# Cross-attention: context rows normalised in place before they are transposed, slot scale moved into the query, scores in three PSUM banks

### Which function is being tuned?

```python
def rmsnorm(x, w): return x * rsqrt(mean(x * x, -1) + 1e-6) * w
Pn = rmsnorm(P, input_norm_w)
k_proj = Pn @ Wk.T ; v_proj = Pn @ Wv.T
for _ in range(3):
    q_proj = rmsnorm(slots, slot_norm_w) @ Wq.T
    scores = einsum('bkd,bmd->bkm', q_proj, k_proj) * D ** -0.5
    attn = softmax(scores, axis=-2)                      # over the 64 slots
    attn = attn / (sum(attn, -1) + 1e-6)                 # over the 1601 rows
    slots = gru_cell(einsum('bkm,bmd->bkd', attn, v_proj), slots, ...)
```

### What does the change do?

Once a row's mean square is known, VectorE and GpSimd multiply the context tiles by `rinv` in place, and only then does TensorE transpose them; the column for the sum becomes 1.0. The slot scale is multiplied into the query (read from PSUM straight as `RB`) before its f16 split. The scores go to three banks, one for each softmax part, and maximum, subtraction and the last part's exponentials read them there, with no pass that multiplies by `rr`. The squares of all rows are now ScalarE's, part by part, and each part has its own `rinv`. The value folds stay ahead of the update, the second one behind the last part's scores. `iw_row` is loaded from the SP queue, ahead of `const`.

```diff
-        T, Q = bank[:, 6, 0:P], bank[:, 6, P:P + C * N]
-
-        FOLD = ((bank[:, 6, :], bank[:, 7, 512 - (G - 512):]), (bank[:, 4, :], bank[:, 5, 0:G - 512]))
+        T, Q = bank[:, 6, 0:P], bank[:, 2, 256:256 + C * N]
+
+        FOLD = ((bank[:, 6, :], bank[:, 0, 512 - (G - 512):]), (bank[:, 4, :], bank[:, 5, 0:G - 512]))
         LN = bank[:, 7, 0:2]
-        HMS, RB = bank[0:N, 7, 8:9], bank[:, 7, 64:64 + N]
+        HMS, RB = bank[0:N, 6, 256:257], bank[:, 6, 320:320 + N]
...
+        SC = [bank[:, b, 0:(t1 - t0) * N].rearrange("p (t n) -> p t n", n=N) for b, (t0, t1) in zip((0, 1, 7), parts)]
...
+            sp.dma_start(iw_row[:], d["iw_row"].broadcast_to([P, D])).then_inc(in_iw, 16)
...
+            pool.memset(X[0:TAIL, MR, :, P:P + 1], 1.0).then_inc(tail_clear, 1)
+            pool.wait_ge(tail_clear, 3)
+            pool.memset(X[:, 0:MR, :, P:P + 1], 1.0).then_inc(tail_clear, 1)
...
-            pool.wait_ge(in_X[2], 32)
-            for t in range(MT - ST, MT):
-                pool.tensor_tensor(sq[:, t - MT + ST], X[:, t, :, 0:P], X[:, t, :, 0:P], ALU.mult).then_inc(sq_done, 1)
+            def normal_pair(k):
+
+                t0 = parts[k][0] + 2
+                pool.wait_ge(rinv_ready, k + 1)
+                pool.tensor_tensor(X[:, t0:t0 + 2, :, 0:P], X[:, t0:t0 + 2, :, 0:P],
+                                   rinv[:, t0:t0 + 2].unsqueeze(2).unsqueeze(3).broadcast_to([P, 2, C, P]),
+                                   ALU.mult).then_inc(xn_pool, 1)
+
             for s in range(ITERS):
                 pool.wait_ge(ms_read, s + 1)
                 pool.tensor_tensor(hr[0:N], hms[0:N], minus_half[0:N, 0:1], ALU.pow).then_inc(hr_ready, 1)
                 if s == 0:
-                    row_norms(0)
-                    row_norms(1)
-
-                t0, t1 = parts[2]
-                pool.wait_ge(rinv_ready, 2)
-                pool.wait_ge(rb_ready, s + 1)
-                pool.tensor_tensor(rr[:, t0:t1], rinv[:, t0:t1].unsqueeze(2).broadcast_to([P, t1 - t0, N]),
-                                   rb[:].unsqueeze(1).broadcast_to([P, t1 - t0, N]), ALU.mult).then_inc(rr_late, 1)
+                    for k in range(3):
+                        row_norms(k)
+                        normal_pair(k)
...
-            def high_query(s):
+            def take_query(s):
                 act.wait_ge(q_full, s + 1)
-                act.activation(q16[:, 0], Q, ACT.Copy, scale=1.0 / WS).then_inc(q_hi, 1)
-
-            def take_rb(s):
-                act.wait_ge(rb_full, s + 1)
-                act.activation(rb[:], RB, ACT.Copy).then_inc(rb_ready, 1)
+                act.activation(q_raw[:], Q, ACT.Copy, scale=1.0 / WS).then_inc(q_out, 1)
...
-                    act.wait_ge(in_X[0], 16)
+                    for k in range(2):
+                        act.wait_ge(in_X[k], 16)
+                        square_rows(*parts[k])
+                        if k == 0:
+                            take_query(s)
                     high_context(0)
-                    square_rows(0, 2)
                     high_context(1)
-                    square_rows(2, TA // 2)
-                    high_context(2)
-                high_query(s)
-                if s == 0:
-                    act.wait_ge(in_X[1], 16)
-                    square_rows(TA // 2, TA // 2 + 2)
-                    high_context(EARLY)
-                    square_rows(TA // 2 + 2, TA)
-                take_rb(s)
-                if s == 0:
                     act.wait_ge(in_X[2], 32)
-                    for g in range(EARLY + 1, len(pairs)):
+                    square_rows(*parts[2])
+                    for g in range(2, len(pairs)):
                         high_context(g)
-                        t = TA + g - EARLY - 1
-                        square_rows(t, t + 1)
                 else:
+                    take_query(s)
...
-                    ins = act.activation(e32[:, t], e32[:, t], ACT.Exp, scale=float(D) ** -0.5,
+                    ins = act.activation(e32[:, t], SC[2][:, t - TA], ACT.Exp, scale=float(D) ** -0.5,
...
-                pe.wait_ge(rb_ready, 1)
+                pe.wait_ge(shifted, 1)
...
-                pe.wait_ge(in_X[min(t0 // (TA // 2), 2)], 16 if t0 < TA else 32)
+                pe.wait_ge((xn_dve, xn_pool)[g % 2 if g < 6 else 0], (1, 1, 2, 2, 3, 3, 4)[g])
...
             def scores(s, k):
-                t0, t1 = halves[k]
+                t0, t1 = parts[k]
                 if s == 0:
-                    pe.wait_ge(XT_lo, (TA // 2, len(pairs))[k])
+                    pe.wait_ge(XT_lo, (2, 4, len(pairs))[k])
                 for passes, ready in ((HIGH, q_hi), (LOW, q_lo)):
                     pe.wait_ge(ready, s + 1)
                     for t in range(t0, t1):
-                        last = split(SC[:, t], lambda a, c: XT16[:, a, c, t * P:(t + 1) * P],
+                        last = split(SC[k][:, t - t0], lambda a, c: XT16[:, a, c, t * P:(t + 1) * P],
                                      lambda b, c: q16[:, b, c * N:(c + 1) * N], passes is HIGH and t == t0,
                                      passes is LOW and t == t1 - 1, passes)
-                        if s and k == 0 and passes is HIGH and t == SPREAD_AT:
-                            spread_scale(s)
...
                 query(s, HIGH, h16_hi)
                 if s == 0:
                     state_squares(s)
                 query(s, LOW, h16_lo)
+                if s:
+                    idle(0, 2)
+                spread_scale(s)
                 if s == 0:
-                    for g in range(EARLY, len(pairs) - 1):
+                    idle(1, 4)
+                    for g in range(4):
                         turn_context(g)
-                        idle(2, 1)
-                    spread_scale(s)
-                scores(s, 0)
-                if s == 0:
-                    turn_context(len(pairs) - 1)
+                    scores(s, 0)
+                    scores(s, 1)
+                    for g in range(4, len(pairs)):
+                        turn_context(g)
                     fold_values(0)
-                scores(s, 1)
-                if s == 0:
+                    scores(s, 2)
                     fold_values(1)
                 else:
+                    for k in range(3):
+                        scores(s, k)
                     for gate in range(3):
                         gate_of_state(s, gate)
 
-                    pe.wait_ge(sc_read, 3 * s + 3)
+                    pe.wait_ge(shifted, 2 * s + 1)
                     idle(0, 8)
...
-            def low_query(s):
+            def scale_query(s):
+                dve.wait_ge(q_out, s + 1)
+                dve.wait_ge(rb_full, s + 1)
+                dve.tensor_tensor(q32[:].rearrange("p (c n) -> p c n", c=C), q_raw[:].rearrange("p (c n) -> p c n", c=C),
+                                  RB.unsqueeze(1).broadcast_to([P, C, N]), ALU.mult).then_inc(q_done, 1)
+                dve.wait_ge(q_done, s + 1)
+                dve.tensor_copy(q16[:, 0], q32[:]).then_inc(q_hi, 1)
                 dve.wait_ge(q_hi, s + 1)
-                dve.scalar_tensor_tensor(q16[:, 1], Q, 1.0 / WS, q16[:, 0], ALU.mult, ALU.subtract).then_inc(q_lo, 1)
+                dve.tensor_tensor(q16[:, 1], q32[:], q16[:, 0], ALU.subtract).then_inc(q_lo, 1)
...
+            def normal_rows(tiles):
+
+                for t in tiles:
+                    ins = dve.tensor_scalar(X[:, t, :, 0:P], X[:, t, :, 0:P], rinv[:, t:t + 1], None, ALU.mult)
+                ins.then_inc(xn_dve, 1)
+
+            def peak(s, n):
+                t0, t1 = parts[n]
+                dve.wait_ge(sc_full, 3 * s + n + 1)
+                dve.reduce_max(mx[:, t0:t1], SC[n], AX_X).then_inc(peaked, 1)
+
+            def shift_down(s, n):
+                t0, t1 = parts[n]
+                dve.wait_ge(peaked, 3 * s + n + 1)
+                dve.tensor_tensor(e32[:, t0:t1], SC[n], bc(mx[:, t0:t1]), ALU.subtract).then_inc(shifted, 1)
...
-                def weigh(n, part):
-                    t0, t1 = part
+                def attend(n):
+                    t0, t1 = parts[n]
...
                 if s:
-                    both_norms(s)
-                dve.wait_ge(rr_done, s + 1)
-                dve.wait_ge(sc_full, 2 * s + 1)
-                read(first)
-                read(middle)
-                peak(0, first)
-                peak(1, middle)
-                shift_down(0, first)
-                if s == 0:
-                    dve.wait_ge(ssq_eps, 2)
-                    dve.wait_ge(rinv_ready, 2)
-                    row_rms()
+                    peak(s, 0)
+                    shift_down(s, 0)
+                else:
                     biases()
-                dve.wait_ge(sc_full, 2 * s + 2)
-                dve.wait_ge(rr_late, s + 1)
-                read(last)
-                total(0, first)
-                shift_down(1, middle)
-                invert(0, first)
-                peak(2, last)
-                weigh(0, first)
-
```

(162 more changed lines are left out.)

10 lines of the change are left out of this document (1 added, 9 removed).

### Where does the old version spend its time?

How to read it: one execution, slowest core, us unless ns; L and a number is a source line. 1 busy time by engine, 2 the same in 40 slices (tenths; PEclk the granted TensorE clock), 3 DMA queues, 4 the chain that set the end, 5 groups by cost and what they waited for, 6 DMA issues and landing times.

```text
span 129.7 us, 3213 instructions; the slowest of 8 cores (127.3 to 129.7 us)
## 1 busy us (share of the span) xinstructions
PE 114.9 (89%) x1314; PEld 72.4 (56%) x1314; DVE 73.1 (56%) x243; ACT 50.2 (39%) x153; POOL 22.9 (18%) x32
## 2 busy tenths in 40 slices
PE   5559869979988999889999999958889999999992
PEld 2146647647957866587663495415465332555572
DVE  0135576998756982649727426999743484233310
ACT  3002988079123594345932027072440023222220
POOL 7010345700003209340092100000000100000000
PEclk9965799999999999999999999999999999999999
DMA  4679899997999999600001998999100000000000
GB/s 40 182 149 243 220 342 360 308 328 230 334 335 330 346 307 317 234 32 0 0 5 23 322 241 264 322 302 402 77 0 0 5 0 0 0 0 5 0 0 20
DMA packets 7756, 21.48 MB, mean 166 GB/s; under 512 B 957, under 2 KB 4799, under 8 KB 6335
## 3 DMA queue, kind: packets, MB, share of 16 engines
q1 hardware_dynamic: 7311, 20.63, 50.8%
q10 hardware_dynamic: 432, 0.66, 2.5%
HBM read 21.22 MB, written 0.07 MB: 164 GB/s over the span
## 4 chain that ended last, share of the span: by engine, by line
PE 33%; issue 24%; DVE 19%; ACT 8%; DMA 7%; SPq 6%; POOL 2%; POOLq 0%; DVEq 0%
PE bank L909 11%; DMA arena<-in_ctx_tail 7%; PE bank L926 6%; SPq L296 5%; PE bank L588 4%; ACT e L482 4%; PE bank L595 2%; PE bank L917 2%; DVE e L1032 2%; PE bank L733 2%; DVE e L1042 2%; DVE mx L1037 2%; DVE rr L1023 2%; PE bank L701 1%; DVE e L1063 1%
## 5 line engine op out<-in xcount | busy, mean ns | idle before, releaser
L595 PE MATMUL bank<-idle 128*128 128x512 f16 x121 | 31.5, 394 | 3.4 <-DVE arena L1294 1.7
L595 PEld LDWEIGHTS bank<-idle 128*128 128x128 f16 x121 | 11.4, 104 | 16.3 <-issue 3.3
L733 PE MATMUL bank<-arena,e 128*64 128x129 f32 x156 | 10.6, 278 | 1.4 <-DVE e L1063 0.8
L733 PEld LDWEIGHTS bank<-arena,e 128*64 128x64 f32 x156 | 8.4, 136 | 4.1 <-DVE e L1063 4.1
L354 POOL TENSOR_TENSOR aqk<-aqk 128x1024 f16<-128x1024 f32 x4 | 8.4, 2128 | 11.9 <-DVE e L1063 11.9
L1368 DVE SCALAR_TENSOR_TENSOR arena<-arena,bank 128x256 f32<-128x256 f32 x8 | 3.4, 419 | 10.7 <-ACT arena L572 10.7
L572 ACT ACTIVATE arena<-bank 128x256 f32<-128x256 f32 x8 | 3.1, 383 | 15.4 <-PE bank L909 15.4
L588 PE MATMUL bank<-q,arena 128*128 128x64 f16 x234 | 7.9, 193 | 0.7 <-ACT q L433 0.7
L347 POOL TENSOR_TENSOR ln_r<-ln_var,minus_half 128x1 f32<-128x1 f32 x3 | 1.7, 558 | 36.4 <-DVE ln_var L968 36.4
L588 PEld LDWEIGHTS bank<-q,arena 128*128 128x128 f16 x234 | 7.2, 98 | 1.3 <-ACT q L433 1.0
L909 PE MATMUL bank<-gu_early,arena 128*64 128x512 f32 x32 | 7.3, 597 | 0.0
(11 more groups left out here) (195 smaller groups left out, 225.3 us busy)
## 6 DMA issues: line engine op xcount, KB each, us to landing
gu_early<-in_gu SPq DMA_DIRECT2D x4, 1024.0 KB, 22.9
aqk<-in_aqk SPq DMA_DIRECT2D x1, 2048.0 KB, 15.6
dn_early<-in_dn SPq DMA_DIRECT2D x4, 512.0 KB, 23.7
aqk<-in_gu SPq DMA_DIRECT2D x2, 1024.0 KB, 10.7
arena<-in_gu SPq DMA_DIRECT2D x2, 1024.0 KB, 13.8
arena<-in_ctx_main SPq DMA_DIRECT2D x3, 512.0 KB, 11.6
av<-in_av SPq DMA_DIRECT2D x1, 1024.0 KB, 17.9
wo<-in_wo SPq DMA_DIRECT2D x1, 1024.0 KB, 20.0
```

Source lines behind the costliest of these rows:

```text
L595: pe.matmul(bank[:, b, :], idle16[:, 0:P], idle16[:], start=True, stop=True)
L733: last = pe.matmul(U[c * N:(c + 1) * N], e32[:, t], X[:, t, c], start=(t == 0), stop=(t == MT - 1))
```

### What were the times without the change?

| | before |
|---|---|
| median of 3 runs | 130.84 us (130.70 to 131.29) |
| profiled execution, time | 131.49 us |
| profiled execution, span of its slowest core | 129.7 us |
| spans of the 8 cores | 127.3 to 129.7 us |
| mean granted TensorE clock of the slowest core | 0.974 |
| busy on that core: PE, VectorE, ScalarE, GpSimd | 114.9, 73.1, 50.2, 22.9 us |
| updates of the first two iterations start on TensorE at | 28.68 and 46.37 us |

### Did it help?

Run time went up by 10.1%.

| | before | after |
|---|---|---|
| median of the runs | 130.82 us | 155.27 us |
| the two runs of the changed kernel that the ratio goes by | | 144.40 and 143.88 us |
| ratio to before, from these two | 1 | 1.101, 95% interval 1.0953 to 1.1067 |
| median core's span (before: profiled execution; after: these two) | 128.6 us | 141.6 and 139.2 us |

The change makes the kernel about 13.2 us slower (10.1% of 130.82 us).

The account below looks back on a forecast made before the run. One serial chain (context, transposes and splits, scores, softmax, update, GRU, three times) was taken to set the end: 130.84 + 4.7 (first iteration) + 1.6 (later iterations) + 0.9 (clock) = 138.0 us, 80% range 134.5 to 141.5 us.

Parts of the forecast that it names:

- The prediction's first sum: First iteration, from transposes to update: the update starts later than the old 28.68 us and ends near 37.8 us; loss 4.7 us.
- The forecast chain: First iteration: squares end 21.7 us, row scale 23.5, fourth pair split 25.0, folds to 34.3, update ends near 37.8 us.
- the 3.75 us taken over: Length of the update in the first iteration, taken from the old kernel's profile: 3.75 us, ending near 37.8 us.
- the loss of 4.7 us: First iteration: update ends near 37.8 us, while VectorE took the old one's end at about 33.1 us; 4.7 us lost.
- the clock term: TensorE gaps between 19 and 25 us could lower the granted clock; 0.9 us added, an even chance of slower folds.
- The later iterations: Second and third iterations: scores wait for the slot scale, gates, fillers and update move back; 0.8 us each, 1.6 us in both.
- the 1.3 us forecast: Later iterations: scores wait for the slot scale and two VectorE steps, starting near 41.5 instead of 40.19 us.
- The rival of the forecast: Early row scales let the shorter softmax pace all three iterations, winning 0.6 us each: 129.0 us; faster by over 0.5%: 5%.

### Why the prediction missed: direction right, start of the kernel not in the sum

**The measured outcome.** The kernel went from 130.8 to about 144 us, ratio 1.101. The forecast was 138.0 us with a range up to 141.5 us: slower, as forecast, but by 13.2 us instead of 7.2 us.

**Main cause.** The row divisors must now exist before the first transpose, so that squares, power, division, transposes, splits, scores and value folds stand in one line. With row division left out altogether and the old order of squares, copies and transposes back (and the old order of loads too), the kernel took 1.0279 times the old one's time; with only the load of the norm weight's row put back in its old place it took 1.0724 times. The difference, 4.45% or 5.8 us (4.0 to 7.6 us by the intervals), is what dividing the rows ahead of the transposes costs. Of it the multiplications are the smaller piece: left out by themselves they gave back 2.0% (1.101 to 1.0809), 2.6 us. So the 13.2 us fall into 3.7 us for the moved load (1.101 to 1.0724), 5.8 us for the row division, and 3.7 us for what is left without either (1.0279: query scaling, three banks, direct reads, fillers). The forecast had nothing, 5.6 us (4.7 us and 0.9 us for the clock) and 1.6 us for them: the row division was about right, the load was missing, and the last piece was 2.1 us too small.

**The step that failed: the start.** The prediction's first sum began at the transposes and took the start of the kernel as unchanged, without a reason. But the diff also moved the norm weight's row ahead of `const` on the SP queue. `const` holds the matrix that the layer norm needs, and the first instruction that reads it went from 6.8 to 9.5 us on core 0. That edit alone, in the old kernel, cost 1.5 us (132.97 us, ratio 1.0113), and taking it out of the changed kernel gave back 3.7 us by the ratios (1.101 to 1.0724, 2.1 us at the least by the intervals). The Trainium skill, "DMA: Bandwidth & Descriptors", section "Queues, rings and completion order", says that a DMA engine takes descriptors of one queue in order and switches between queues by packets; the traces agree with the first half: `const` came 2.7 us later for a row issued ahead of it on its own queue, and the later issue, at 1.63 instead of 1.18 us, is only 0.45 us of that. With the 2.4 us by which the start grew, the forecast would have been 140.4 us, inside its own range but still short of 144 us; with the 3.7 us by the ratios, 141.7 us.

**The first iteration: the chain was right, its reference was not.** The forecast chain (squares, divisors, division, transposes, folds, update) was laid on the times of the old kernel's core 7, where the first state is there at 12.59 us. Core 0 of the changed kernel starts at 13.80 us, 1.2 us later:

| end of | forecast, plus 1.2 us | measured, core 0 |
|---|---|---|
| last part's squares | 22.9 us | 23.9 us |
| its divisors | 24.7 us | 25.4 us |
| split of the fourth pair | 26.2 us | 27.8 us |
| last transposes | 28.9 us | 29.8 us |
| first fold | 31.7 us | 32.4 us |
| last scores | 32.7 us | 33.3 us |
| second fold, update starts | 35.5 us | 35.9 us |
| update | 39.0 us | 39.0 us |

Two steps on the way took longer than forecast. The last part's squares ended 1.0 us late, since they stand behind two copies on ScalarE that wait for the first transposes, and these started only at 19.33 us, behind the first division. And from the last divisors to the split of the fourth pair it took 2.4 instead of 1.5 us. Both go back to the division on VectorE: two row tiles took 1.50 us and three took 1.76 us, at 0.34 us each but for one in each group that took 1.24 and 1.23 us while GpSimd multiplied its own pair. Shorter steps behind them (power, middle scores and last transposes, last scores) won most of it back. The update gave back the last 0.4 us, with 3.09 us instead of the 3.75 us taken over, since its weights were ready when it began. So the iteration took 25.2 us as forecast; but the loss of 4.7 us was reckoned against the one old core with a late start and a low clock (20.5 us), and the median old core took 19.8 us, so the chain's own price was 5.4 us. That its end was met to 0.1 us is partly luck, as late and early steps cancelled.

**The clock.** The forecast added 0.9 us for slower folds. Core 0 of the changed kernel had 0.50 from 18 to 26 us and its iteration still took 25.2 us, the length of the forecast chain without the clock term. A low clock cost more where it fell on the last transposes and the first fold. On core 1 of the changed kernel the granted clock was 0.50 from 30 to 32 us, after TensorE had been idle for 3.2 us; the last transposes took 2.37 instead of 1.29 us, the first fold 3.13 instead of 2.75 us, and the iteration 27.2 instead of 25.2 us:

```profile
29.24 1.12 PE L572 MATMUL bank<-q,arena 128*128 128x64 f16 x24 [3.22 <-DVE arena L1098]
...
30.17 2.37 PE L635 MATMUL bank<-const,arena 128*128 128x128 f32 x10
```

With the load put back the median of eight cores was 26.8 us, 1.6 us over core 0 of the changed kernel. The term had the right sign and was too small for most cores, and it can't simply be bought back: with 12 more fillers in TensorE's gaps of the first iteration that iteration came to 25.8 us in the median, yet the kernel's ratio was 1.0977, the same within the interval.

**The later iterations.** The forecast gave them 1.6 us, 0.8 us each; the rest of the kernel grew by 1.8 us with the load put back and 2.7 us on the two cores of the changed kernel. For a core's span the total was near, the split was not. In the third iteration, at full clock, the loss was zero: with the load put back every core took 15.7 us from the second update's result to the third's, as before. The scores started 1.2 us later, near the 1.3 us forecast, and the update 0.6 us later behind the fillers, but it then ran in 3.1 instead of 3.75 us. Its length was again taken over from the old kernel and was too long. In the second iteration the loss was 0.8 us at full clock, the forecast's number (17.9 us on cores 0 and 1 of the changed kernel against 17.1 us), but by another sum: the update was shorter here too, and the slot scale's power on GpSimd took 1.20 instead of 0.55 us, behind a 0.94 us VectorE pass over the state weights that now starts just ahead of it. With the load put back it took 18.6 us in the median, and six of the eight cores had a granted clock of 0.81 in part of it. That fillers hold the update was shown: when they were cut from eight to two in the kernel without row division, the third iteration went from 15.7 to 14.4 us and the kernel from 135.04 to 131.14 us, a gain that is larger than the third iteration explains.

**The rival of the forecast** (the shorter softmax sets the pace, 129.0 us) needed divisors that come early and fillers that do not hold TensorE. Neither held. Even with no row division and two fillers the kernel only drew level (0.998, 0.9936 to 1.0024).

**What stays open.** The parts found (2.4 us at the start, 5.4 to 7.4 us in the first iteration, 1.8 to 2.7 us in the rest) make up about 10 to 12.5 us of a core's span. The remainder to 13.2 us would be the wider spread of the cores, whose slowest one sets the time. Which of query scaling, three banks and fillers makes the last piece of 3.7 us was tried for the fillers only, and no run isolated why a given core's clock falls.

### What carries over to other kernels?

A normalisation applied to an operand ahead of TensorE puts its whole reduction (squares, power, multiplication) in series with the first matmul; applied to the result it runs beside it, and the pass that it costs may well be off the path. When a pass is taken off an engine, look at what TensorE does at that moment: fillers and gates in its program order keep the update where it was until they are cut too. And read a diff for its loads: one small row put ahead of a constant on the same queue cost 1.5 us in the old kernel and 3.7 us by the ratios in the changed one, where the pass over the scores was reckoned to win 1.8 us in all three iterations together.

### What did the runs show of the hardware?

VectorE and GpSimd held each other up. The counts of the seven row multiplications on VectorE, core 0 of the changed kernel (durations in ns, smallest, median, largest):

```profile
L1001 DVE TENSOR_SCALAR arena<-arena,rinv x7: 340/344/1236, 17.8 to 26.8; 128x256 f32<-128x256 f32 x7
```

Three of the seven were slow, and each ran beside GpSimd's multiplication of its own pair: 1.24 us in the first part, 0.77 us in the second and 1.23 us in the third. The one of 1236 ns ended at 19.28 us, 0.42 us after GpSimd's (17.82 to 18.86 us); alone it takes 0.34 us. The other way round, GpSimd's power of the slot scale, 0.55 us when it stands alone at 62.10 us, took 1.20 us (45.77 to 46.97 us) when VectorE's pass of 0.94 us had started at 45.62 us, and ended 0.41 us after it. The Trainium skill, "SBUF — State Buffer", section "Who interferes with whom", describes one port pair that the two engines take as an exclusive lock, so that the later one waits for the whole instruction of the first; both of these agree with it.

The granted clock had stretches of 0.81, between its two levels (1.2 and 2.4 GHz). In the kernel before, no core was under full clock from 20 to 72 us. In the same kernel with only the norm weight's row moved ahead of `const`, cores 0 to 3, one die, all had 0.81 or 0.82 from 28 to 36 us, and cores 4 to 7 had 1.00. Core 0 of it (stretch, then busy time of PE, PEld, DVE, ACT and POOL, granted clock, DMA share, GB/s):

```profile
24.00:28.00 4.00, 4.00 (x41) 2.78 (x40) 3.90 (x18) 1.36 (x3) 1.80 (x2) 0.98 0.94 342
28.00:32.00 4.00, 3.52 (x41) 2.61 (x41) 3.50 (x14) 3.58 (x14) 0.00 (x0) 0.81 0.87 238
```

TensorE had been busy for all of the 4 us before it, as it had been from 32 to 36 us on core 0 of the kernel with more filler before that one fell to 0.86 and 0.81. But cores 4 to 7 were busy for the same 4 us and kept full clock, so busy work on a core is not enough by itself, and what brings the 0.81 was not tried.
